# Nine more dummy matmuls at the start, the gate/up weights on ScalarE's DMA queue, and the bias split later in VectorE's order

## The chip, the cores and the metric

One Trainium2 chip, all 8 cores. Each core runs the same program on one of eight batch elements, with no communication between cores. The metric is the device time in microseconds of the slowest core, before: 75.26 us, the median of 3 runs.

## The reference

`L0_attn_x` has the shape (8, 512, 128). For each batch element of 512 tokens by 128 features the block computes a macaron layer:

```python
x = x + 0.5 * ffn(layernorm(x))          # "front"
x = x + attention(layernorm(x))          # 16 query heads in 4 groups, 4 key/value heads of 8, causal
x = x + 0.5 * ffn(layernorm(x))          # "back"

def ffn(x):                              # int32 weights, scaled by 1/127; hidden width 384
    gate = einsum('bsd,hd->bsh', x, wg); up = einsum('bsd,hd->bsh', x, wu)
    return einsum('bsh,dh->bsd', silu(gate) * up, wd)

def attention(x):
    q, k, v = x @ Wq + bq, x @ Wk + bk, x @ Wv + bv
    out = softmax(mask(q k^T / sqrt(8))) v
    return layernorm(out) * ln_g + ln_b, then @ Wo + bo
```

## The kernel before

**Tiles.** A core holds its 512 tokens as four tiles of 128 tokens (numbers 0 to 3). The names in the text are a kind and a tile: `gate.front.3` is the gate product of tile 3 in the first feed-forward part.

**Orders.** Nothing is looped over at run time. Four tables in the source (`PE_ORDER`, `SCALAR_ORDER`, `VECTOR_ORDER`, `POOL_ORDER`) list the steps of each engine, one after the other; each engine executes its list strictly in that order, and each step first waits on the semaphores of what it reads. In `PE_ORDER` the number behind the slash is the PSUM bank.

**The start**, which is the part that the change touches:

- SyncE issues seven loads from one queue, without waits: `load(0)` (tile 0 of x, 64 KB), `load(1)` (the identity and tiles 1 to 3 of x, 256 KB), `wgu` (gate and up weights as int32, 384 KB), `wd` (down weights, 192 KB), `load(2)` (q, k and v weights and biases, 320.5 KB), `packed16` (160 KB), `load(3)` (masks, ln_g, Wo, ln_b, bo, 352.5 KB).
- VectorE takes layernorm statistics of tile 0 when `load(0)` is there, then of tile 1 and 2, which need `load(1)`, and only then normalises tile 0 (`norm.ln1.0`, L562). GpSimd turns each variance into a reciprocal root (`var_eps`, L650, and `power`, L654).
- TensorE runs two dummy matmuls on zeros (`warm`, shown at the helper's line L289; 128x512), then the transposes of the normalised tiles (`turn.ln1`, L315). ScalarE rounds each transpose to f16 (`high`, L465), VectorE takes the remainder (`low`, L567), and TensorE multiplies both parts by the weights (`gate` and `up`, six matmuls of 128 columns each, L289).
- ScalarE converts the weights to f16 (`gate_up_weights`, L449, behind `high.ln1.0` and ahead of `high.ln1.1` in its order), later the masks (`masks`, L461), and behind `tanh.front.3` (L473) the q weights and the down weights (`down_weights`, L453).
- VectorE then does for each tile `gated` (L572, needs tanh), `hmul` (L579, needs up), and after TensorE's `down` (f32, three matmuls of which the trace shows six records) `residual` (L584).
- The k/v bias split is three short VectorE steps: `bkv_high` (L528), `bkv_low` (L533) and `bq_scaled` (L524). They need `load(2)`. TensorE needs `bkv_low` for the first time in `kv.1`, and ScalarE needs `bq_scaled` in `q_high.1`; both are reached after `turn.ln2.1`.

Behind `kv.0` come scores, softmax, the mix with v, the output projection and the second feed-forward part, all unchanged.

Of the kernel before, what the change touches and what calls it, by code (L numbers as in the profile page):

```python
# [37 lines left out]


PE_ORDER = """  # L40
    warm.0/0 warm.1/0 turn.ln1.0/0 turn.ln1.1/1 gate.front.0/0 turn.ln1.3/1 gate.front.1/2 up.front.1/3 gate.front.3/1
    up.front.3/0 up.front.0/2 down.front.1.0/1 turn.ln1.2/0 down.front.3.0/3 down.front.0.0/1 gate.front.2/0 up.front.2/3
    bias.0/1 turn.ln2.1/2 warm.2/4 kv.1/2 q.1/3 turn.ln2.0/0 down.front.2.0/4 kv.0/0 q.0/4 turn.ln2.3/2 q_spread.1/3 q.3/2
    kv.3/5 turn.ln2.2/0 scores.1.0/3 scores.1.1/1 scores.1.2/2 q.2/0 scores.1.3/4 kv.2/6 scores.1.4/4 scores.1.5/3
# [25 lines left out]
"""  # L70
VECTOR_ORDER = """
    stats.ln1.0 aggr.ln1.0 stats.ln1.1 stats.ln1.2 aggr.ln1.1 norm.ln1.0 stats.ln1.3 aggr.ln1.3 norm.ln1.1 low.ln1.0
    norm.ln1.3 low.ln1.1 aggr.ln1.2 bkv_high.0 bkv_low.0 bq_scaled.0 norm.ln1.2 low.ln1.3 gated.front.0 gated.front.1
    hmul.front.1.0 gated.front.3 hmul.front.3.0 hmul.front.0.0 residual.front.1 stats.ln2.1 aggr.ln2.1 low.ln1.2
    residual.front.3 stats.ln2.3 residual.front.0 aggr.ln2.3 norm.ln2.1 stats.ln2.0 aggr.ln2.0 gated.front.2 hmul.front.2.0
    norm.ln2.0 norm.ln2.3 k_low.1 q_low.1 residual.front.2 stats.ln2.2 aggr.ln2.2 v_diag.1 k_low.0 q_low.0 v_diag.0 norm.ln2.2
    wo_g.0 q_low.3 bo_all.0 k_low.3 rmax.1.0 v_diag.3 rmax.1.3 q_low.2 rmax.1.2 k_low.2 rmax.1.5 rmax.1.6 rmax.1.1 rmax.1.7
# [98 lines left out]
def macaron(nc, packed, packed16, wgu, wd, out):  # L176
    with ExitStack() as ctx:
        def sb(name, shape, dt=F32):
            return ctx.enter_context(nc.sbuf_tensor(name, [P] + shape, dt))
# [12 lines left out]
        wgu_i, wd_i = sb("wgu_i", [2 * HIDDEN], I32), sb("wd_i", [HIDDEN], I32)  # L192
# [6 lines left out]
        warm = sb("warm_zeros", [BANK], F16)  # L199
# [10 lines left out]
        high, low = ({n: sb(f"{n}_{part}", [TILES, P], F16) for n in ("ln1", "ln3")} for part in ("high", "low"))  # L210
# [24 lines left out]
        def bank(*step):  # L235
# [6 lines left out]
        consts_loaded, gu_loaded, down_loaded = (ctx.enter_context(nc.semaphore(n)) for n in  # L242
                                                 ("consts_landed", "gate_up_landed", "down_landed"))
# [3 lines left out]
        def after(*step):  # L247

            return done[step[0]], NTH[step]
# [10 lines left out]
        @block.sync  # L260
        def _(sp):
            def load(n):
                a, z = PACK[LOADS[n][0]][0], PACK[LOADS[n][1]][1]
                sp.dma_start(params[:, a:z], packed[:, a:z]).then_inc(loaded[n], 16)  # L264

            load(0)
            load(1)
            sp.dma_start(wgu_i[:, :], wgu).then_inc(gu_loaded, 16)
            sp.dma_start(wd_i[:, :], wd).then_inc(down_loaded, 16)  # L269
            load(2)  # L270
            sp.dma_start(params16[:, :], packed16).then_inc(consts_loaded, 16)
            load(3)
            for i in [s[2] for s in VECTOR if s[:2] == ("residual", "back")]:
                sp.wait_ge(*after("residual", "back", i))
                sp.dma_start(out[P * i:P * i + P, :], y[:, i, :]).then_inc(stored, 16)
            sp.wait_ge(stored, 16 * TILES)

        @block.tensor
        def _(pe):
# [20 lines left out]
            def wo_mean(_):  # L300

                pe.wait_ge(means_set, 1)
                pe.wait_ge(*after("wo_g", 0))
                return part(begin("wo_mean", 0)[:, 0:D], mean_of[:, :], wo_g[:, :], start=True)
# [138 lines left out]
        @block.scalar  # L443
        def _(act):
            activate, copy = nc.scalar.activation, nc.scalar.copy

            def gate_up_weights(_):
                act.wait_ge(gu_loaded, 16)
                return activate(wgu_s[:, :], wgu_i[:, :], ACT.Copy, scale=WSCALE)  # L449

            def down_weights(_):
                act.wait_ge(down_loaded, 16)
                return activate(wd_s[:, :], wd_i[:, :], ACT.Copy, scale=WSCALE)  # L453
# [64 lines left out]
        def _(dve):  # L518
# [3 lines left out]
            def bq_scaled(_):  # L522
                dve.wait_ge(*load_of("bq"))
                return v.tensor_scalar(bq_s[:, :], par("bq"), QSCALE, None, ALU.mult)  # L524

            def bkv_high(_):
                dve.wait_ge(*load_of("bkv"))
                return v.tensor_copy(bias_rows[:, :], par("bkv"))  # L528
# [222 lines left out]
```

## Time and profile before

| what | value |
|---|---|
| device time, median of 3 runs | 75.26 us (74.78 to 75.58) |
| profiled execution, slowest core (core 5), first to last instruction | 74.1 us |
| profiled execution, all cores | 72.1 to 74.1 us |
| busy on core 5: PE / DVE / ACT / POOL | 62.8 / 53.6 / 39.6 / 21.1 us |
| the chain that ended last, by engine | PE 58%, DVE 14%, DMA 10%, ACT 8% |
| HBM read | 1.77 MB |

The profile gives the profiled execution's own time only as the span of each core; the 1.16 us between the 74.1 us and the median of the runs lie outside the first and last instruction or are run-to-run spread. A row of the timeline reads: start, duration, engine, line, operation, output<-inputs, shape, count, and in brackets how long the engine had been idle and what ended that. Rows of consecutive equal instructions are merged, their count behind the x. The column of the granted clock reads 1.00 in every stretch of this run; which level TensorE ran at can be read from the distance between the starts of its matmuls.

### The profile page before, as it was taken

The page shows a single profiled execution, that of the slowest core. Times are in us where ns is not written, and L with a number is a line of the kernel's source. Part 1 is how long each engine was busy: PE and PEld are TensorE (multiplying, and loading weights), DVE is VectorE, ACT ScalarE, POOL GpSimd, SP SyncE. Part 2 cuts the span into 40 slices and gives each one's busy share as a digit, 9 for nine tenths or more (in the row PEclk, how much of TensorE's full clock was granted, in tenths as well). Part 3 has the DMA queues.
Part 4 walks back from the last instruction along what each step waited for, and adds up shares of the span by engine and source line. Part 5 has one row for each costly group of instructions (what it writes and reads, how often), then busy time and mean ns, then how long its engine had stood idle before and what let it go on. Part 6 is the DMA issues. An engine that isn't in the chain of part 4 may idle for free.

```text
span 74.1 us, 1876 instructions; the slowest of 8 cores (72.1 to 74.1 us)
## 1 busy us (share of the span) xinstructions
PE 62.8 (85%) x704; PEld 43.3 (58%) x704; DVE 53.6 (72%) x151; ACT 39.6 (53%) x93; POOL 21.1 (29%) x53
## 2 busy tenths in 40 slices
PE   3122949999898999999999999998999999968970
PEld 0000829998787676535574536575655786845950
DVE  1264279667877999999989889996686521978960
ACT  6004437013258735764838759559699995521200
POOL 7165500043489589000000000001266620232000
PEclk9999999999999999999999999999999999999999
DMA  0959810000000000000000000000000000000112
GB/s 8 205 141 286 239 77 0 0 0 0 0 4 9 0 0 4 4 0 9 0 0 0 0 0 9 0 0 0 9 0 0 0 9 0 0 0 0 42 31 78
DMA packets 1593, 2.16 MB, mean 29 GB/s; under 512 B 176, under 2 KB 1072, under 8 KB 1584
## 3 DMA queue, kind: packets, MB, share of 16 engines
q1 hardware_dynamic: 1584, 2.03, 11.1%
q8 instruction: 6, 0.10, 0.6%
q14 instruction: 3, 0.02, 0.1%
HBM read 1.77 MB, written 0.26 MB: 27 GB/s over the span
## 4 chain that ended last, share of the span: by engine, by line
PE 58%; DVE 14%; DMA 10%; ACT 8%; issue 3%; SPq 2%; POOL 1%; DVEq 0%
PE banks L289 55%; DMA params<-packed 10%; DVE m_part L608 7%; ACT probs L505 6%; PE banks L315 3%; PE banks L430 1%; SPq L264 1%; DVE attended L624 1%; POOL inner_rstd L654 1%; DVE back_hu L579 1%; DVE ln_low L567 1%; DVE rden L619 1%; ACT ln_turned L469 1%; ACT ln_high L465 1%; SPq L269 1%
## 5 line engine op out<-in xcount | busy, mean ns | idle before, releaser
L505 ACT ACTIVATE probs<-banks 128x512 f32<-128x512 f32 x36 | 19.5, 606 | 5.5 <-PE banks L289 5.4
L608 DVE TENSOR_REDUCE m_part<-banks 128x4 f16<-128x512 f32 (+3 forms) x36 | 20.6, 620 | 0.9 <-PE banks L289 0.6
L289 PE MATMUL banks<-k_diag,q_rows 128*128 128x512 f16 (+3 forms) x40 | 11.6, 349 | 0.1
L289 PE MATMUL banks<-q_rows,k_diag 128*128 128x512 f16 (+1 forms) x40 | 11.4, 359 | 0.1
L289 PE MATMUL banks<-probs,v_diag 128*32 128x128 f32 (+1 forms) x320 | 11.2, 267 | 0.1
L289 PE MATMUL banks<-ln_high,wgu_s 128*128 128x128 f16 x48 | 8.1, 252 | 2.8 <-DVE ln_low L567 1.4
L289 PEld LDWEIGHTS banks<-probs,v_diag 128*32 128x32 f32 x320 | 7.3, 109 | 4.2 <-issue 2.2
L650 POOL TENSOR_SCALAR inner_var<-inner_mv 128x1 f32<-128x1 f32 x4 | 0.9, 218 | 28.6 <-DVE inner_mv L557 28.5
L289 PE MATMUL banks<-ln_low,wgu_s 128*128 128x128 f16 x48 | 8.1, 254 | 0.0
L289 PEld LDWEIGHTS banks<-ln_high,wgu_s 128*128 128x128 f16 x48 | 5.5, 115 | 4.2 <-ACT wgu_s L449 1.5
L289 PE MATMUL banks<-masks_b 128*128 128x128 bf16 (+1 forms) x32 | 7.4, 246 | 0.0
L654 POOL TENSOR_TENSOR ln_rstd<-ln_var,neg_half 128x1 f32<-128x1 f32 x12 | 6.8, 568 | 0.9
L315 PE MATMUL banks<-params,ln_xn 128*128 128x128 f32 x12 | 4.2, 347 | 3.3 <-DVE ln_xn L562 3.3
L465 ACT CAST ln_high<-banks 128x128 f16<-128x128 f32 x8 | 2.1, 267 | 8.2 <-PE banks L315 8.2
L650 POOL TENSOR_SCALAR ln_var<-ln_mv 128x1 f32<-128x1 f32 x12 | 2.7, 222 | 13.5 <-DVE ln_mv L557 13.4
L289 PEld LDWEIGHTS banks<-k_diag,q_rows 128*128 128x128 f16 x40 | 3.5, 97 | 4.0 <-issue 2.0
L289 PEld LDWEIGHTS banks<-ln_low,wgu_s 128*128 128x128 f16 x48 | 5.5, 115 | 0.1
L673 POOL TENSOR_TENSOR k_diag<-k_rows,params 128x256 f16<-128x256 f16 x8 | 5.2, 668 | 1.3 <-DVE k_rows L598 1.3
L289 PEld LDWEIGHTS banks<-q_rows,k_diag 128*128 128x128 f16 x40 | 3.6, 97 | 3.4 <-ACT probs L505 0.4
L289 PE MATMUL banks<-wd_s,front_hu 128*128 128x128 f32 x24 | 5.1, 382 | 0.0
L567 DVE TENSOR_TENSOR ln_low<-banks,ln_high 128x128 f16<-128x128 f32 x8 | 2.3, 285 | 3.8 <-ACT ln_high L465 3.8
L289 PEld LDWEIGHTS banks<-wd_s,front_hu 128*128 128x128 f32 x24 | 4.7, 293 | 0.2 <-issue 0.2
(81 smaller groups left out, 102.0 us busy)
## 6 DMA issues: line engine op xcount, KB each, us to landing
wgu_i<-wgu SPq DMA_DIRECT2D x1, 384.0 KB, 5.0
params<-packed SPq DMA_DIRECT2D x1, 352.5 KB, 7.4
params<-packed SPq DMA_DIRECT2D x1, 320.5 KB, 7.1
params<-packed SPq DMA_DIRECT2D x1, 256.0 KB, 2.8
out<-y SPq DMA_DIRECT2D x4, 64.0 KB, 1.6
wd_i<-wd SPq DMA_DIRECT2D x1, 192.0 KB, 6.0
params<-packed SPq DMA_DIRECT2D x1, 160.0 KB, 7.0
params<-packed SPq DMA_DIRECT2D x1, 64.0 KB, 1.9
```

Of the source, the lines that this page charges most:

```text
L264: sp.dma_start(params[:, a:z], packed[:, a:z]).then_inc(loaded[n], 16)
L269: sp.dma_start(wd_i[:, :], wd).then_inc(down_loaded, 16)
L289: return mm(ps, w, x, start=start, stop=True, skip_group_check=True)
L315: return nc.tensor.transpose(begin("turn", name, i)[:, 0:P], rows, par("ident"))
L430: last = nc.tensor.transpose(ps[:, a, :, :], mixed[:, i, P * a:P * a + P], par("ident"))
L465: return copy(high[name][:, i, :], bank("turn", name, i)[:, 0:P])
L505: return activate(probs[i][:, e, :], bank("logits", i, e), ACT.Exp)
L567: return v.tensor_tensor(low[name][:, i, :], bank("turn", name, i)[:, 0:P], high[name][:, i, :], ALU.subtract)
L608: return v.tensor_reduce(o, bank("scores", i, c)[:, 0:ROWS * (z - a)].rearrange("p (a u b k) -> p a b u k", a=PAIRS, b=IN_PAIR, k=KB), AX. ...
L650: return g_.tensor_scalar(ln[name]["var"][:, i:i + 1], ln[name]["mv"][:, i, 1:2], EPS, None, ALU.add)
L654: return g_.tensor_tensor(ln[name]["rstd"][:, i:i + 1], ln[name]["var"][:, i:i + 1], neg_half[:, :], ALU.pow)
L673: last = g_.tensor_tensor(k_diag[:, a, u, :, :], k_rows[:, u, :].unsqueeze(2).to_broadcast(shape), heads[:, a, :, :].unsqueeze(1).to_broad ...
```

## The change

Four edits:

1. `PE_ORDER`: seven more dummy matmuls ahead of the first transpose, one between the first and the second, one behind the second. A dummy waits for nothing but the zeroed tile, and what follows it in its bank doesn't wait for it.
2. `VECTOR_ORDER`: the three steps of the bias split move from ahead of `norm.ln1.2` to ahead of `residual.front.1`.
3. The load of `wgu` leaves SyncE's queue,
4. and ScalarE issues it as its first instruction.

```diff
 PE_ORDER = """
-    warm.0/0 warm.1/0 turn.ln1.0/0 turn.ln1.1/1 gate.front.0/0 turn.ln1.3/1 gate.front.1/2 up.front.1/3 gate.front.3/1
+    warm.0/0 warm.1/0 warm.8/0 warm.9/0 warm.10/0 warm.11/0 warm.12/0 warm.13/0 warm.14/0 turn.ln1.0/0 warm.15/2 turn.ln1.1/1
+    warm.16/2 gate.front.0/0 turn.ln1.3/1 gate.front.1/2 up.front.1/3 gate.front.3/1
...
-    norm.ln1.3 low.ln1.1 aggr.ln1.2 bkv_high.0 bkv_low.0 bq_scaled.0 norm.ln1.2 low.ln1.3 gated.front.0 gated.front.1
-    hmul.front.1.0 gated.front.3 hmul.front.3.0 hmul.front.0.0 residual.front.1 stats.ln2.1 aggr.ln2.1 low.ln1.2
+    norm.ln1.3 low.ln1.1 aggr.ln1.2 norm.ln1.2 low.ln1.3 gated.front.0 gated.front.1
+    hmul.front.1.0 gated.front.3 hmul.front.3.0 hmul.front.0.0 bkv_high.0 bkv_low.0 bq_scaled.0 residual.front.1 stats.ln2.1 aggr.ln2.1 low.ln1.2
...
             load(1)
-            sp.dma_start(wgu_i[:, :], wgu).then_inc(gu_loaded, 16)
             sp.dma_start(wd_i[:, :], wd).then_inc(down_loaded, 16)
...
             activate, copy = nc.scalar.activation, nc.scalar.copy
+            act.dma_start(wgu_i[:, :], wgu).then_inc(gu_loaded, 16)
```

VectorE, from the remainder of tile 1 to the first residual, before:

```order
L567 TENSOR_TENSOR ln1_low<-banks,ln1_high 128x128 [waits high_done]
L557 BN_AGGR ln1_mv<-ln1_bn 128x2 [waits stats_done]
L528 CAST bias_rows<-params 128x128 [waits load2_landed]
L533 TENSOR_TENSOR bias_rows<-params,bias_rows 32x128 [waits bkv_high_done]
L524 TENSOR_SCALAR bq_s<-params 128x1 [waits load2_landed]
L562 TENSOR_SCALAR ln1_xn<-params,ln1_mv,ln1_rstd 128x128 [waits power_done]
L567 TENSOR_TENSOR ln1_low<-banks,ln1_high 128x128 [waits high_done]
L572 SCALAR_TENSOR_TENSOR front_h<-front_th,banks 128x384 [waits tanh_done] x2
L579 TENSOR_TENSOR front_hu<-front_h,banks 128x384 [waits gated_done,up_done]
L572 SCALAR_TENSOR_TENSOR front_h<-front_th,banks 128x384 [waits tanh_done]
L579 TENSOR_TENSOR front_hu<-front_h,banks 128x384 [waits gated_done,up_done] x2
L584 SCALAR_TENSOR_TENSOR x_front<-banks,params 128x128 [waits down_done]
```

The same stretch after:

```order
L568 TENSOR_TENSOR ln1_low<-banks,ln1_high 128x128 [waits high_done]
L558 BN_AGGR ln1_mv<-ln1_bn 128x2 [waits stats_done]
L563 TENSOR_SCALAR ln1_xn<-params,ln1_mv,ln1_rstd 128x128 [waits power_done]
L568 TENSOR_TENSOR ln1_low<-banks,ln1_high 128x128 [waits high_done]
L573 SCALAR_TENSOR_TENSOR front_h<-front_th,banks 128x384 [waits tanh_done] x2
L580 TENSOR_TENSOR front_hu<-front_h,banks 128x384 [waits gated_done,up_done]
L573 SCALAR_TENSOR_TENSOR front_h<-front_th,banks 128x384 [waits tanh_done]
L580 TENSOR_TENSOR front_hu<-front_h,banks 128x384 [waits gated_done,up_done] x2
L529 CAST bias_rows<-params 128x128 [waits load2_landed]
L534 TENSOR_TENSOR bias_rows<-params,bias_rows 32x128 [waits bkv_high_done]
L525 TENSOR_SCALAR bq_s<-params 128x1 [waits load2_landed]
L585 SCALAR_TENSOR_TENSOR x_front<-banks,params 128x128 [waits down_done]
```

The wait for `load(2)` no longer stands ahead of tile 2's normalisation and tile 3's remainder; the three steps now stand directly ahead of the first residual.

TensorE, its first instructions (without the weight loads), before:

```order
L289 MATMUL banks<-warm_zeros 128x512 [waits warm_zeroed] x2
L315 MATMUL banks<-params,ln1_xn 128x128 [waits norm_done,load1_landed]
L315 MATMUL banks<-params,ln1_xn 128x128 [waits norm_done]
L289 MATMUL banks<-ln1_high,wgu_s 128x128 [waits low_done,gate_up_weights_done]
L289 MATMUL banks<-ln1_low,wgu_s 128x128
```

After:

```order
L289 MATMUL banks<-warm_zeros 128x512 [waits warm_zeroed] x9
L315 MATMUL banks<-params,ln1_xn 128x128 [waits norm_done,load1_landed]
L289 MATMUL banks<-warm_zeros 128x512 [waits warm_zeroed]
L315 MATMUL banks<-params,ln1_xn 128x128 [waits norm_done]
L289 MATMUL banks<-warm_zeros 128x512 [waits warm_zeroed]
L289 MATMUL banks<-ln1_high,wgu_s 128x128 [waits low_done,gate_up_weights_done]
L289 MATMUL banks<-ln1_low,wgu_s 128x128
```

Nine dummies stand ahead of the first transpose where there were two, and one behind each of the first two transposes.

SyncE's issues before:

```order
L264 DMA params<-packed 128x128
L264 DMA params<-packed 128x512
L268 DMA wgu_i<-wgu 128x768
L269 DMA wd_i<-wd 128x384
L264 DMA params<-packed 128x641
```

and ScalarE's first instructions after:

```order
L446 DMA wgu_i<-wgu 128x768
L466 ACT_TABLE_LOAD
L466 CAST ln1_high<-banks 128x128 [waits turn_done]
L450 ACTIVATE wgu_s<-wgu_i 128x768 [waits gate_up_landed]
L466 CAST ln1_high<-banks 128x128 [waits turn_done] x2
```

The weights' load stands third on SyncE before, and first on ScalarE after, ahead of the table load; on SyncE everything behind it moves up by one place.

## Rows read from the trace of the kernel before

**Rows 1.** Spans and granted clock of three cores.

```profile
core 1: 72.1 us, clock 1.000
...
core 5: 74.1 us, clock 1.000
...
core 7: 72.5 us, clock 1.000
```

**Rows 2.** Timeline of TensorE on core 5, the slowest.

```profile
1.18 1.03 PE L289 MATMUL banks<-warm_zeros 128*128 128x512 f16 x2 [1.18 <-DVE warm_zeros L520]
4.91 0.45 PE L315 MATMUL banks<-params,ln_xn 128*128 128x128 f32 x1 [2.70 <-DVE ln_xn L562]
...
11.00 0.26 PE L289 MATMUL banks<-ln_high,wgu_s 128*128 128x128 f16 x1 [1.10 <-DVE ln_low L567]
...
13.06 1.62 PE L289 MATMUL banks<-wd_s,front_hu 128*128 128x128 f32 x6
...
14.68 2.61 PE L289 MATMUL banks<-wd_s,front_hu 128*128 128x128 f32 x12
...
20.99 0.32 PE L289 MATMUL banks<-params,bias_rows 128*128 128x384 f16 x1
```

**Rows 3.** Timeline of TensorE on core 1, one of the fastest.

```profile
8.05 0.29 PE L289 MATMUL banks<-ln_high,wgu_s 128*128 128x128 f16 x1
...
11.78 0.22 PE L289 MATMUL banks<-ln_high,wgu_s 128*128 128x128 f16 x1
...
12.91 0.91 PE L289 MATMUL banks<-wd_s,front_hu 128*128 128x128 f32 x6 [0.52 <-ACT wd_s L453]
...
13.76 1.51 PE L289 MATMUL banks<-wd_s,front_hu 128*128 128x128 f32 x12
...
19.07 0.32 PE L289 MATMUL banks<-params,bias_rows 128*128 128x384 f16 x1
```

**Rows 4.** Timeline of VectorE on core 1.

```profile
5.55 0.49 DVE L553 BATCH_NORM_STATS2 ln_bn<-params 128x6 f32<-128x128 f32 x2 [2.03 <-DMA params<-packed]
...
8.34 0.29 DVE L567 TENSOR_TENSOR ln_low<-banks,ln_high 128x128 f16<-128x128 f32 x1
...
12.21 0.56 DVE L572 SCALAR_TENSOR_TENSOR front_h<-front_th,banks 128x384 f32<-128x384 f32 x1
...
13.85 0.29 DVE L584 SCALAR_TENSOR_TENSOR x_front<-banks,params 128x128 f32<-128x128 f32 x1
```

**Rows 5.** Timeline of core 5, the other engines.

```profile
1.64 0.42 SPq L268 DMA_DIRECT2D wgu_i<-wgu  x1
...
6.69 0.84 ACT L449 ACTIVATE wgu_s<-wgu_i 128x768 f16<-128x768 int32 x1 [1.03 <-DMA wgu_i<-wgu]
...
7.72 0.29 DVE L567 TENSOR_TENSOR ln_low<-banks,ln_high 128x128 f16<-128x128 f32 x1 [0.94 <-ACT ln_high L465]
...
8.49 0.57 POOL L654 TENSOR_TENSOR ln_rstd<-ln_var,neg_half 128x1 f32<-128x1 f32 x1
...
9.67 0.23 DVE L528 CAST bias_rows<-params 128x128 f16<-128x128 f32 x1 [1.57 <-DMA params<-packed]
...
10.32 0.34 DVE L562 TENSOR_SCALAR ln_xn<-params,ln_mv,ln_rstd 128x128 f32<-128x128 f32 x1
...
10.93 0.46 ACT L461 CAST masks_b<-params 128x320 bf16<-128x320 f32 x1 [1.14 <-DMA params<-packed]
...
11.83 0.49 ACT L473 ACTIVATE front_th<-banks 128x384 f32<-128x384 f32 x1 [0.45 <-PE banks L289]
...
12.36 0.55 DVE L572 SCALAR_TENSOR_TENSOR front_h<-front_th,banks 128x384 f32<-128x384 f32 x1
```

**Rows 6.** ScalarE on core 7: the wait for the gate/up weights.

```profile
7.59 0.84 ACT L449 ACTIVATE wgu_s<-wgu_i 128x768 f16<-128x768 int32 x1 [1.83 <-DMA wgu_i<-wgu]
```

**Rows 7.** DMA issues of core 5: size, microseconds from issue to landing.

```profile
params<-packed SPq DMA_DIRECT2D x1, 352.5 KB, 7.4
...
params<-packed SPq DMA_DIRECT2D x1, 256.0 KB, 2.8
```

## The prediction

> **What bounds the kernel now.** I read the spans of all cores first, since the metric is the slowest core. They differ by 2.0 us: core 5 takes 74.1 us, core 1 72.1 us [rows 1]. Then I looked for the point from which all cores are alike. The bias matmul of `kv.0` starts at 20.99 us on core 5 and at 19.07 us on core 1 [rows 2, 3]; to the end it is 53.1 and 53.0 us. So everything that separates the cores, and everything that this change touches, lies in the first 20 us; behind it the programs run in step, and a microsecond gained before `kv.0` is a microsecond of span.
>
> What separates them there is TensorE's clock. The six records of `down.front.1` take 1.62 us on core 5 and 0.91 us on core 1; the next twelve take 2.61 us on core 5 and 1.51 us on core 1 [rows 2, 3]. On core 1 matmuls of 128 columns go from a duration of 0.29 us to 0.22 us by 11.78 us [rows 3]: that is the step from the 1.2 GHz level to the 2.4 GHz level. It came after work that had begun at 8.05 us, with one short hole. On core 5, with a hole of 1.10 us ahead of 11.00 us [rows 2], it came only near 17 us. The granted clock of the rows reads 1.000 for both [rows 1], so the durations have to tell it.
>
> The second thing is a chain through VectorE. On core 5 it stands still for 1.57 us for the third parameter load, because `bkv_high` is next in its order; `norm.ln1.2` follows only at 10.32 us, though its reciprocal root was ready at 8.49 + 0.57 = 9.06 us [rows 5]. TensorE's hole of 1.10 us hangs on that [rows 2].
>
> **The model: when `gated.front.3` starts.** On core 1 `gated.front.3` starts at 12.21 us and `residual.front.1` at 13.85 us, VectorE working without a break in between [rows 4]; its span is 72.1 us [rows 1]. So on a core with the fast clock, span = start of `gated.front.3` + 59.9 us. Three terms can set that start, once the bias split has left:
>
> - The load of x. Core 1 took its statistics at 5.55 us, when the second load was there, and the remainder of tile 1 at 8.34 us [rows 4], 2.79 us later. From that remainder to the root of tile 2 it is 9.06 - 7.72 = 1.34 us, and from `norm.ln1.2` to `gated.front.3` 12.36 - 10.32 = 2.04 us, with 0.04 us between [rows 5]. Sum: landing + 6.21 us.
> - The weights. On core 5 the conversion starts at 6.69 us and the remainder at 7.72 us, 1.03 us later [rows 5]; with the 3.42 us above: landing + 4.45 us. On core 7, where it starts at 7.59 us [rows 6], this gives 12.04 us.
> - The masks. ScalarE copies them at 10.93 us for 0.46 us, tanh of tile 3 takes 0.49 us [rows 5]: landing + 0.95 us = 11.88 us, at most 0.1 us less for overlap.
>
> **The bias split moved** (VectorE). Its wait costs nothing in the new place: the load is there at 9.67 us, the steps are reached near 13.7 us. Gain: core 5's 12.36 us becomes the largest of the three terms. Cost: the three steps took 10.32 - 9.67 = 0.65 us [rows 5], and now stand directly ahead of `residual.front.1`. Queued behind them are that residual, its statistics (GpSimd and `turn.ln2.1` wait for them) and the remainder of tile 2 (`gate.front.2` waits). On core 1 VectorE had no slack there, so I charge all 0.65 us: span = `gated.front.3` + 60.55 us. What waits for the split itself comes behind `turn.ln2.1`, over 2 us later, and sees nothing of it.
>
> **The gate/up load on ScalarE's queue.** ScalarE's issue takes about SyncE's 0.42 us [rows 5]; its table load moves back by that and is hidden, as ScalarE has nothing to do until the first transpose. SyncE's four issues behind it move up by 0.42 us. The weights no longer queue behind x, which takes their term below the others on cores like 7. The price is on the second load: it took 2.8 us on core 5 [rows 7] and landed just before 5.55 us on core 1 [rows 4], both with the weights behind it; now 384 KB travel beside it. From below: nothing changes, or it gains, and it lands at 4.0 us (1.2 + 2.8). From above: x and the weights land together when all three loads are through, which before was 6.69 to 7.59 us [rows 5, 6], less 0.4 us for the earlier issue: 6.3 to 7.2 us. I take 5.9 us for the slowest core, between the slow landings of now and the lower edge of that bound, because the early loads are small and partly ahead. So the first term is 5.9 + 6.21 = 12.11 us; the masks give 11.5 to 11.9 us and don't bind.
>
> The Trainium skill, "DMA: Bandwidth & Descriptors", section "Issuing engines are not separate DMA queues", says that transfers issued by several engines run on the same 16 DMA engines and interleave, so that a second issuer saves no more than the issuing time. By that rule this part is worth 0.42 us to the later loads and takes bandwidth from x; its outcome is the second rival below. No row of before has two issuers at once, so the trace does not say yet.
>
> **The dummies.** Two took 1.03 us including the tail of the last, from 1.18 us [rows 2]; seven more at about 0.43 us each (an estimate: 512 columns at 1.2 GHz) end at about 5.1 us. The first transpose started at 4.91 us on core 5 [rows 2], where the second load was early, so they delay nothing by more than 0.2 us. The one behind each transpose fits in while the next tile is normalised, and before `gate.front.0`, which waits for the weights' conversion; at most 0.1 us there, and `gate.front.3` waits for VectorE anyway. The benefit: 3.9 us of unbroken work, about as much as core 1 had done before its clock rose (8.05 to 11.7 us), so some cores will be fast from about 5 us. Others will not, but without the hole before `gate.front.3` they work from about 8.4 us on nearly without a break and should rise by 12 to 14 us. That is soon enough: only `down.front.1` and what follows is long on TensorE, and VectorE, now 0.65 us later, covers the rest. Core 7 rose near 14 us and had 72.5 us [rows 1]. So I count the whole clock term of core 5: 20.99 - 19.07 = 1.92 us, less the 0.15 us by which its `gated.front.3` was later, 1.77 us.
>
> **The sum.** Span of the slowest core: 12.11 + 60.55 = 72.66 us, against 74.1 us. The same by parts on core 5: -1.77 (clock), -0.25 (12.36 to 12.11), +0.65 (split), -1.37 us in all, 72.7 us. The median of the runs stands 1.16 us above the profiled span; with that on top: **73.8 us**.
>
> **Rivals.**
>
> 1. The loads gain from two queues: second load at 5.2 us or earlier, masks at about 10.4 us. The first term gives 11.4, the masks 11.3 us: 71.95 us, 73.1 us of device time. For it: on core 5 nothing that is waited for landed between 4.0 and 6.69 us, so there may be room. Against: the same bytes in all.
> 2. The weights hold x back to 6.4 to 7.2 us. The term gives 12.6 to 13.4 us, spans of 73.2 to 74.0 us, device time 74.3 to 75.1 us: the gain of the clock is eaten on the way. For it: equal shares between two queues.
> 3. The dummies don't do what they are for: the clock falls again in the pause of 1 to 2 us behind them and in the new pause before `down.front.1`, or a core misses it altogether and rises after 15 us. It then has up to core 5's 1.77 us again: 72.66 + 0.7 to 1.77 us, device time 74.5 to 75.6 us. Against it: after its rise no core of before fell back, but none had long pauses either. The Trainium skill, "TensorE: Matmul & The Clock Gate", section "HAM oscillation — how this bites in real kernels", warns that waits between bursts of matmuls throttle the clock again; the trace shows the slow start but no such fall.
> 4. Slower: the second load goes fully behind the weights. Loads with others ahead of them took 7.4 us from issue to landing [rows 7]; the second, issued at 1.16 us, would land at 8.56 us: 14.77 + 60.55 = 75.3 us, device time 76.5 us. It decides from a landing of 7.4 us on (no gain) and 8.1 us (1% slower).
>
> **How the numbers follow.** Forecast (landing 5.3 to 6.3 us, clock up in time): 0.60, 73.2 to 74.3 us. Rival 1: 0.12. Rival 2: 0.14. Rival 3: 0.09. Rival 4: 0.05. About 1% is what a measurement of this kernel can tell from no change, 0.75 us. Faster than 74.5 us: forecast, rival 1 and a third of rival 2, 0.77. Slower than 76.0 us: rival 4, 0.04 to 0.05. The rest, 0.18, is within 1%. The range runs from rival 1's 73.0 us to 74.8 us; above it lie the upper part of rival 2, most of rival 3 and rival 4, together under 0.2.
>
> **What the profile of the changed kernel would show.** `gate.front.3` starts without VectorE's wait for a parameter load ahead of `norm.ln1.2`; the three bias steps stand at about 13.8 us with `residual.front.1` directly behind; `down.front.1` takes about 0.9 us on every core; the cores' spans lie within about 1 us; from the bias matmul of `kv.0` to the end it is still 53.05 us. Wrong would be: statistics of tile 1 after 6.4 us on a core, twelve f32 records in more than 2 us, or a slack of VectorE ahead of `residual.front.1`, which would make the 0.65 us smaller.

## The result and the profile after

The changed kernel takes 77.09 us (median of 4 runs, 77.03 to 77.23) against 75.42 us for the kernel before on the same chip: ratio 1.0273, 95% interval 1.0197 to 1.0349. It is slower; forecast were 73.8 us. A second set of 4 runs (e5_full below) gave 77.09 us again, against 75.76 us for the kernel before: ratio 1.0162. Ratios and intervals, here and below, are worked out from the runs in the fast state alone (in the slow one the cores of one die run at a lower clock and later), so a ratio is not exactly the quotient of the two medians, and the profiles of e9_after_x and e13_one_queue are not of such a run.

Spans and granted clock of the slowest and the fastest core, to be held against [rows 1]:

```profile
core 0: 75.2 us, clock 0.955
...
core 3: 73.6 us, clock 0.954
```

All cores are late: the fastest takes 73.6 us, where it was 72.1. Core 0 is read below. VectorE (what ended the idle time before an instruction stands in brackets), to be held against [rows 4]:

```profile
4.50 0.29 DVE L554 BATCH_NORM_STATS2 ln_bn<-params 128x6 f32<-128x128 f32 x1 [3.38 <-DMA params<-packed]
...
8.38 0.49 DVE L554 BATCH_NORM_STATS2 ln_bn<-params 128x6 f32<-128x128 f32 x2 [3.38 <-DMA params<-packed]
...
12.54 0.35 DVE L563 TENSOR_SCALAR ln_xn<-params,ln_mv,ln_rstd 128x128 f32<-128x128 f32 x1 [1.00 <-POOL ln_rstd L655]
...
14.60 0.55 DVE L573 SCALAR_TENSOR_TENSOR front_h<-front_th,banks 128x384 f32<-128x384 f32 x1
...
16.18 0.22 DVE L529 CAST bias_rows<-params 128x128 f16<-128x128 f32 x1
16.44 0.28 DVE L534 TENSOR_TENSOR bias_rows<-params,bias_rows 32x128 f16<-32x128 f32 x1
16.75 0.15 DVE L525 TENSOR_SCALAR bq_s<-params 128x1 f32<-128x1 f32 x1
16.82 0.28 DVE L585 SCALAR_TENSOR_TENSOR x_front<-banks,params 128x128 f32<-128x128 f32 x1
```

The second load (tiles 1 to 3 of x) is waited for until 8.38 us; over the cores of this and the second profile of the kernel that is 6.63 to 8.38 us, where the kernel before had 3.97 to 5.59 us. `gated.front.3` starts at 14.60 us. The wait for the third load is gone from ahead of `norm.ln1.2`, and the split stands directly ahead of the residual. The DMA issues of core 0, size and time from issue to landing, against [rows 7]:

```profile
wgu_i<-wgu ACTq DMA_DIRECT2D x1, 384.0 KB, 4.2
...
params<-packed SPq DMA_DIRECT2D x1, 256.0 KB, 7.2
```

The chain of waits of core 0 has that load as its first large piece (start, duration):

```profile
1.15 7.21 DMA params<-packed
```

ScalarE of core 0:

```profile
0.72 0.40 ACTq L446 DMA_DIRECT2D wgu_i<-wgu  x1
...
9.98 0.85 ACT L450 ACTIVATE wgu_s<-wgu_i 128x768 f16<-128x768 int32 x1
```

The weights were there at 4.9 us (0.72 + 4.2) and are converted at 9.98 us: they are early by 5 us, and x is late. The swap could be read in the trace of before, which has SyncE's first two issues, ahead of the weights', in one row, and ScalarE free from the same moment (core 0 of the kernel before):

```profile
0.73 0.86 SPq L264 DMA_DIRECT2D params<-packed  x2
```

```profile
0.72 1.28 ACT L465 ACT_TABLE_LOAD   x1 [0.72 <-PEq L745]
```

An instruction put first on ScalarE starts at 0.72 us; the load of x, second on SyncE, starts near 1.16 us. So "first on the other queue" means issued ahead of x, not beside it. That x then also lands behind what was issued ahead of it on another queue, no row of before shows; the experiments below do. TensorE of core 0, against [rows 2] and [rows 3]:

```profile
1.18 3.86 PE L289 MATMUL banks<-warm_zeros 128*128 128x512 f16 x9 [1.18 <-DVE warm_zeros L521]
9.33 0.45 PE L315 MATMUL banks<-params,ln_xn 128*128 128x128 f32 x1 [4.29 <-DVE ln_xn L563]
...
15.29 0.91 PE L289 MATMUL banks<-wd_s,front_hu 128*128 128x128 f32 x6
```

And its busy time and granted clock in stretches of core 0 (columns: stretch, its length, busy time and count for PE, PE's weight loads, DVE, ACT, POOL, then PE's clock, the DMA share and GB/s):

```profile
6.00:8.00 2.00, 0.00 (x0) 0.00 (x0) 0.00 (x0) 0.00 (x0) 0.00 (x0) 1.00 0.97 208
8.00:10.00 2.00, 0.67 (x2) 0.21 (x2) 1.23 (x7) 0.19 (x2) 0.88 (x3) 0.54 0.54 203
...
12.00:14.00 2.00, 2.00 (x21) 1.92 (x20) 1.46 (x4) 1.48 (x4) 0.75 (x2) 0.50 0.00 0
14.00:16.00 2.00, 1.93 (x19) 1.78 (x17) 1.79 (x5) 1.10 (x3) 0.00 (x0) 0.75 0.00 0
```

From 6 to 8 us TensorE, VectorE, ScalarE and GpSimd stand still and the DMA engines are 97% busy. TensorE has nothing between the dummies and 9.33 us; its clock falls to the 1.2 GHz level in that pause (granted clock 0.54 from 8 to 10 us), and is back at 2.4 GHz for `down.front.1` (0.91 us). The clock is not what is slow here.

### The profile page after: what moved, and what is told of

It reads as the page before. It is cut to its first block, busy times and chain, and to the rows that moved or that the text cites. A ratio compares the mean times of both kernels' runs of the same rounds, so it can differ in the third digit from the quotient of the medians.

```text
span 75.2 us, 1894 instructions; the slowest of 8 cores (73.6 to 75.2 us)
## 1 busy us (share of the span) xinstructions
PE 64.5 (86%) x713; PEld 42.8 (57%) x713; DVE 53.3 (71%) x151; ACT 39.4 (52%) x93; POOL 21.3 (28%) x53
## 3 DMA queue, kind: packets, MB, share of 16 engines
HBM read 1.77 MB, written 0.26 MB: 27 GB/s over the span
## 4 chain that ended last, share of the span: by engine, by line
PE 57%; DVE 15%; DMA 10%; ACT 8%; issue 4%; POOL 2%; SPq 0%; DVEq 0%
PE banks L289 53%; DMA params<-packed 10%; DVE m_part L609 7%; ACT probs L506 6%; PE banks L315 3%; PE banks L430 1%; DVE ln_bn L554 1%; DVE front_hu L580 1%; DVE attended L625 1%; POOL ln_rstd L655 1%; POOL inner_rstd L655 1%; DVE back_hu L580 1%; DVE rden L620 1%; ACT ln_turned L470 1%; ACT ln_high L466 1%
## 5 line engine op out<-in xcount | busy, mean ns | idle before, releaser
L289 PE MATMUL banks<-warm_zeros 128*128 128x512 f16 x17 | 7.2, 533 | 1.2 <-DVE warm_zeros L521 1.2
L554 DVE BATCH_NORM_STATS2 ln_bn<-params 128x6 f32<-128x128 f32 x4 | 1.1, 288 | 6.8 <-DMA params<-packed 6.8
L315 PEld LDWEIGHTS banks<-params,ln_xn 128*128 128x128 f32 x12 | 1.9, 154 | 6.2 <-DMA params<-packed 5.0
```

The source lines that it names most:

```text
L289: return mm(ps, w, x, start=start, stop=True, skip_group_check=True)
L315: return nc.tensor.transpose(begin("turn", name, i)[:, 0:P], rows, par("ident"))
L554: return v.bn_stats(ln[name]["bn"][:, i, :], source[name](i))
```

## The experiments

The theory from the trace: **order of issue.** The weights are issued ahead of x and so land ahead of it. Its rivals: that the two queues as such disturb each other, and that another part of the change makes the loss. Times are medians; "before" is the kernel before, run beside it on the same chip.

### The parts of the change

**e1_bias**: the bias split moved, nothing else.

```diff
-    norm.ln1.3 low.ln1.1 aggr.ln1.2 bkv_high.0 bkv_low.0 bq_scaled.0 norm.ln1.2 low.ln1.3 gated.front.0 gated.front.1
+    norm.ln1.3 low.ln1.1 aggr.ln1.2 norm.ln1.2 low.ln1.3 gated.front.0 gated.front.1
-    hmul.front.1.0 gated.front.3 hmul.front.3.0 hmul.front.0.0 residual.front.1 stats.ln2.1 aggr.ln2.1 low.ln1.2
+    hmul.front.1.0 gated.front.3 hmul.front.3.0 hmul.front.0.0 bkv_high.0 bkv_low.0 bq_scaled.0 residual.front.1 stats.ln2.1 aggr.ln2.1 low.ln1.2
```

> The kernel before with the bias split moved, alone. Theory (x held up by the gate/up load is the whole loss; the rest of the forecast holds): start of gated.front.3 = the largest of second load + 6.21, weights + 4.45, masks + 0.95, span = that + 60.55 us. With the landings of before (second load 4.0 to 5.6, weights 6.7 to 7.7, masks 10.7 to 10.9 us) this is 11.8 to 12.2 us and 72.3 to 72.7 us per core; the hole of 1.1 us in TensorE ahead of gate.front.3 shrinks under 0.5 us, so the clock rises by about 14 us on every core. Device time 0.5 to 1.0 us under the kernel before. Rival (the move itself costs: its 0.65 us ahead of the residual outweighs the hole): device time equal to or up to 0.7 us above before.

Measured: 74.56 us, before 75.95, ratio 0.9838 (0.9791 to 0.9885); spans 72.1 to 72.5 us. Core 5:

```profile
12.00 0.55 DVE L572 SCALAR_TENSOR_TENSOR front_h<-front_th,banks 128x384 f32<-128x384 f32 x1
...
13.59 0.22 DVE L528 CAST bias_rows<-params 128x128 f16<-128x128 f32 x1
...
14.23 0.28 DVE L584 SCALAR_TENSOR_TENSOR x_front<-banks,params 128x128 f32<-128x128 f32 x1
```

12.00 + 60.55 = 72.55 us against a span of 72.5: the model with the exposed 0.65 us holds. `down.front.1` takes 0.91 us on six cores, 1.00 and 1.09 us on the others. So the clock term is won by this move alone: without the wait ahead of `norm.ln1.2` TensorE has no hole ahead of `gate.front.3`.

**e2_dummies**: the nine added dummies, nothing else.

```diff
-    warm.0/0 warm.1/0 turn.ln1.0/0 turn.ln1.1/1 gate.front.0/0 ...
+    warm.0/0 warm.1/0 warm.8/0 ... warm.14/0 turn.ln1.0/0 warm.15/2 turn.ln1.1/1 warm.16/2 gate.front.0/0 ...
```

> The kernel before with the nine dummies, alone. Theory: some cores have the fast clock from about 5 us, the others are as before, with the hole ahead of gate.front.3 still there; the slowest core keeps a slow clock in down.front.1, so the time is within 0.5 us of before, rather below. Rival (the clock rises with the dummies and falls in the pause, and comes back later than it does without dummies): slower by 0.3 us or more, with a granted clock of 0.5 in the rows of the first 14 us.

Measured: 75.72 us (12 runs), before 75.95, ratio 0.9954 (0.9919 to 0.9988). TensorE of core 0, and two stretches of it:

```profile
10.91 0.22 PE L289 MATMUL banks<-ln_high,wgu_s 128*128 128x128 f16 x1 [1.54 <-DVE ln_low L567]
...
12.96 1.62 PE L289 MATMUL banks<-wd_s,front_hu 128*128 128x128 f32 x6 [0.63 <-DVE front_h L572]
14.59 2.15 PE L289 MATMUL banks<-wd_s,front_hu 128*128 128x128 f32 x12
```

```profile
11.00:13.00 2.00, 1.37 (x19) 1.00 (x18) 1.78 (x5) 1.50 (x4) 0.00 (x0) 0.88 0.00 0
13.00:15.00 2.00, 2.00 (x9) 2.00 (x10) 1.28 (x4) 0.17 (x1) 0.00 (x0) 0.50 0.00 0
```

The dummies lift the clock early, and it falls again: on cores 0, 3 and 5 at 12.5 to 13.2 us, behind the old hole, and on core 4 at 10.0 us, so that `down.front` runs at the low level again on these four. That is the prediction's third rival. It is common where the bias split still makes the hole; without it single cores show it too (core 5 of e4_bias_dummies and of e7_x_scalar, with 1.36 and 1.61 us for `down.front.1`). The Trainium skill, "TensorE: Matmul & The Clock Gate", section "HAM oscillation — how this bites in real kernels", warns of waits between bursts of matmuls. The traces agree in this: in the changed kernel the clock falls at 8.2 us, in the pause from 5.04 to 9.33 us, and here, on core 0, it falls at 12.5 us, 1.6 us after a wait of 1.54 us had ended.

**e3_queue**: the load on ScalarE's queue, nothing else.

```diff
-            sp.dma_start(wgu_i[:, :], wgu).then_inc(gu_loaded, 16)
...
+            act.dma_start(wgu_i[:, :], wgu).then_inc(gu_loaded, 16)
```

> The kernel before with the gate/up load issued by ScalarE, alone. Theory: the second load lands at 6.9 to 8.4 us as in the changed kernel, gated.front.3 starts 6.2 us later, without the 0.65 us of the split behind it: spans of 73.5 to 74.5 us on cores with the fast clock, more where the clock is late; device time 0.5 to 2 us above before. Rival (the delay of x comes only together with the other parts, for instance through the dummies): second load at 4 to 5.6 us and a time within 0.3 us of before or below.

Measured: 76.89 us, before 75.95, ratio 1.0113 (1.0069 to 1.0157). The second load lands at 6.54 to 8.68 us. Core 1:

```profile
8.68 0.49 DVE L553 BATCH_NORM_STATS2 ln_bn<-params 128x6 f32<-128x128 f32 x2 [2.94 <-DMA params<-packed]
...
11.76 0.19 DVE L528 CAST bias_rows<-params 128x128 f16<-128x128 f32 x1
...
14.89 0.55 DVE L572 SCALAR_TENSOR_TENSOR front_h<-front_th,banks 128x384 f32<-128x384 f32 x1
```

This part alone costs 0.9 us and makes the late landing. It explains why the parts don't add up (-1.4, -0.2 and +0.9 us alone, +1.3 to +1.7 us together): with x this late the third load is there when VectorE reaches the split, which then fits into the wait for tile 2's root. 8.68 + 6.21 = 14.89 us, with the split in its old place. So under the late load the old place is free, and the new one costs its 0.65 us. The late load also leaves the other cores without the hole: `down.front.1` takes 0.91 us on six of the eight, 1.18 and 1.23 us on cores 5 and 1.

**e4_bias_dummies**: the changed kernel with the load of the weights back in third place on SyncE.

```diff
+            sp.dma_start(wgu_i[:, :], wgu).then_inc(gu_loaded, 16)
...
-            act.dma_start(wgu_i[:, :], wgu).then_inc(gu_loaded, 16)
```

> The changed kernel with the gate/up load back on SyncE's queue, third. Theory (only the queue loses): spans of 72.3 to 72.8 us on all cores, device time 0.7 to 1.2 us under before and 2.3 to 2.9 us under the changed kernel; it equals or beats the bias move alone. Rival (the pause behind the dummies brings the clock down and it comes back late): slower than the bias move alone by 0.3 us or more, with granted clocks of 0.5.

Measured: 74.86 us, before 75.95, ratio 0.9871 (0.9824 to 0.9918). That it equals or beats e1_bias did not come: its median is 0.3 us above, though the intervals overlap. The load's place accounts for 77.09 - 74.86 = 2.2 us in the whole change (the two medians are from different chips). The two loads on core 1, for the comparison with e13_one_queue below:

```profile
wgu_i<-wgu SPq DMA_DIRECT2D x1, 384.0 KB, 5.3
...
params<-packed SPq DMA_DIRECT2D x1, 256.0 KB, 4.1
```

### Order or queue

**e5_full**: the changed kernel again, beside the next three.

> The changed kernel itself again, beside the next three. From the runs so far: the second load at 6.9 to 8.4 us, slowest span 75.2 us, 77.0 to 77.2 us; 1 to 2.5% above before.

Measured: 77.09 us, before 75.76, ratio 1.0162 (1.0126 to 1.0199).

**e6_late**: the weights still from ScalarE, but after the second load has landed.

```diff
+            act.wait_ge(loaded[1], 16)
             act.dma_start(wgu_i[:, :], wgu).then_inc(gu_loaded, 16)
```

> The changed kernel, but ScalarE waits for the second load (identity and tiles 1 to 3 of x) before it issues the gate/up load. Theory (the weights' packets go ahead of x's on the DMA engines): the second load lands at 4 to 5.2 us again, the weights 2.5 to 3.5 us behind it at 6.9 to 8.2 us, gated.front.3 at 11.7 to 12.6 us, spans of 72.3 to 73.2 us, device time 74.2 to 75.1 us. Rival (a queue of ScalarE's own is slow or SyncE's becomes slow by its presence, whatever travels): the second load still lands after 6 us, or the weights need over 4.5 us, device time above 76 us.

Measured: 78.41 us, before 75.76, ratio 1.0330 (1.0294 to 1.0366). The theory's numbers missed, and the rival's (weights over 4.5 us, time above 76 us) came. The second load is on time again, its last packet at 4.8 to 5.6 us, but now the weights are last (ScalarE, core 0):

```profile
5.12 0.38 ACTq L447 DMA_DIRECT2D wgu_i<-wgu  x1
...
11.42 0.84 ACT L451 ACTIVATE wgu_s<-wgu_i 128x768 f16<-128x768 int32 x1 [4.34 <-DMA wgu_i<-wgu]
```

The weights' first packet comes at 6.9 to 7.4 us and their last at 10.0 to 11.1 us, on every core behind the last packet of all that SyncE had issued (9.1 to 10.2 us), own queue or not. That ScalarE's queue is slow as such does not fit the changed kernel, where the same load needed 3.5 to 5.3 us. The model's term for the weights holds: 11.42 + 4.45 = 15.87 us, `gated.front.3` starts at 15.88 us.

**e7_x_scalar**: the mirror. x goes first on ScalarE's queue, the weights stay on SyncE's, next to tile 0; split and dummies as changed.

```diff
             load(0)
-            load(1)
+            sp.dma_start(wgu_i[:, :], wgu).then_inc(gu_loaded, 16)
...
-            act.dma_start(wgu_i[:, :], wgu).then_inc(gu_loaded, 16)
+            a1, z1 = PACK[LOADS[1][0]][0], PACK[LOADS[1][1]][1]
+            act.dma_start(params[:, a1:z1], packed[:, a1:z1]).then_inc(loaded[1], 16)
```

> Bias split and dummies as in the changed kernel, the gate/up load third on SyncE's queue as before, but the second load (x) issued by ScalarE. Theory (what ScalarE issues goes ahead of what stands in SyncE's queue): the second load lands at 3.3 to 4.5 us on all cores, the weights at 6.7 to 7.7 us as before, masks 10.6 to 10.9 us; device time 74.0 to 74.6 us, at most 0.4 us better than without it, since weights and masks then set the pace. Rival (both queues share, and one lagging DMA engine holds up the last packets whichever queue they are in): the second load at 5 us or later on some cores and device time equal to or above the kernel with bias and dummies alone (74.9 us).

Measured: 74.45 us, before 75.76, ratio 0.9817 (0.9757 to 0.9877). Core 0:

```profile
wgu_i<-wgu SPq DMA_DIRECT2D x1, 384.0 KB, 5.6
...
params<-packed ACTq DMA_DIRECT2D x1, 256.0 KB, 3.2
```

Two queues at work, and x lands at 3.4 to 4.9 us by its packets (3.3 to 4.5 us were expected).

**e9_after_x**: the weights issued 0.45 us later from ScalarE.

```diff
+            act.wait_ge(zeroed, 1)
             act.dma_start(wgu_i[:, :], wgu).then_inc(gu_loaded, 16)
```

> The changed kernel, with one wait more: ScalarE issues the load of the gate/up weights only when VectorE has zeroed the dummies' tile (about 1.2 us), so 0.45 us later than in the changed kernel (0.72 us) and just behind the second load, which SyncE issues at 1.15 us. Theory 'order of issue' (whichever queue: what is issued first is transferred first): the second load lands at 4.0 to 5.7 us as in the kernel before, the weights at 6.2 to 7.4 us, gated.front.3 starts at 11.4 to 12.0 us, spans 72.0 to 72.6 us, device time 73.9 to 74.6 us. Rival 'a second queue takes its share': the two still travel side by side from two queues, the second load lands at 6.5 us or later, gated.front.3 from 12.7 us on, device time 75.1 us or more.

Measured: 77.81 us, before 76.00, ratio 1.0276 (1.0207 to 1.0345). The issue came at 1.15 us, the same moment as SyncE's of x, not behind it, so this is a tie and not the order that was meant. Core 3:

```profile
wgu_i<-wgu ACTq DMA_DIRECT2D x1, 384.0 KB, 7.3
...
params<-packed SPq DMA_DIRECT2D x1, 256.0 KB, 7.6
```

Both land late: by their packets the weights at 6.0 to 8.5 us, x at 6.8 to 8.8 us (on cores 0 to 3 alone 6.2 to 8.1 and 7.0 to 8.5 us). On every core the weights' first packet comes ahead of x's, by 0.2 to 0.9 us. For a tie the expectation of "order of issue" was wrong and that of the rival right.

**e10_after_x0**: the weights issued when tile 0 has landed.

```diff
+            act.wait_ge(loaded[0], 16)
             act.dma_start(wgu_i[:, :], wgu).then_inc(gu_loaded, 16)
```

> The changed kernel, with ScalarE waiting for the first load (tile 0 of x, landing near 2.6 us) before it issues the weights: issue at about 2.7 us, behind the second load, the down weights and the third load, about beside the 160 KB load and ahead of the last one. Theory 'order of issue': the second load lands at 4.0 to 5.7 us, the weights at 8 to 10 us, between the places of e9 (6.2 to 7.4) and of e6_late (10.1 to 11.1), gated.front.3 = that + 4.45 us = 12.5 to 14.5 us, device time 74.9 to 76.9 us. Rival 'a second queue takes its share': on a queue of its own the weights pass what waits on SyncE's, and land by 7.2 us; gated.front.3 by 12.0 us, device time below 74.6 us.

Measured: 78.01 us, before 76.00, ratio 1.0269 (1.0184 to 1.0353). ScalarE, core 0:

```profile
2.76 0.37 ACTq L447 DMA_DIRECT2D wgu_i<-wgu  x1
...
10.69 0.84 ACT L451 ACTIVATE wgu_s<-wgu_i 128x768 f16<-128x768 int32 x1 [3.80 <-DMA wgu_i<-wgu]
```

x is on time (last packet at 3.5 to 5.7 us). The weights land at 9.7 to 10.6 us, as if in SyncE's queue at the place where they were issued: on every core ahead of `load(3)`, which SyncE issued 0.3 to 0.5 us later (10.6 to 10.9 us), and within 0.8 us of the 160 KB load, issued at 2.6 us (9.2 to 10.1 us). That is even later than the 8 to 10 us expected, and so is the time (74.9 to 76.9 us expected). The rival (7.2 us at the latest) falls.

**e13_one_queue**: no second queue at all, but the order of the changed kernel.

```diff
             load(0)
+            sp.dma_start(wgu_i[:, :], wgu).then_inc(gu_loaded, 16)
             load(1)
...
-            act.dma_start(wgu_i[:, :], wgu).then_inc(gu_loaded, 16)
```

> The changed kernel with all loads on SyncE's queue again, but in the order that its landings had: load(0), the gate/up weights, load(1), and the rest. Theory 'the order does it' (384 KB ahead of x): the weights land at 4.0 to 5.5 us, the second load at 6.3 to 7.6 us, gated.front.3 starts at 12.5 to 13.8 us, device time 74.9 to 76.3 us, clearly above the 74.4 to 74.9 us of the same kernel with x ahead. Rival 'two queues do it' (the transfers get in each other's way only when they come from two queues): the second load lands by 6.0 us, and the device time is 74.0 to 74.8 us.

Measured: 77.97 us, before 75.98, ratio 1.0244 (1.0176 to 1.0311). One of its four executions, the profiled one, had a single core (2) at 311.6 us and stays out of the ratio; the other three have a median of 77.84 us. The rows are of core 1 of the profiled execution:

```profile
wgu_i<-wgu SPq DMA_DIRECT2D x1, 384.0 KB, 4.3
...
params<-packed SPq DMA_DIRECT2D x1, 256.0 KB, 6.2
```

Issued at 1.62 us, x is there at 7.8 us, on the other cores at 7.5 to 8.6 us by its packets. One queue and the wrong order lose the same 2% as two queues. e4_bias_dummies differs from this run in nothing but the order of these two issues, and has 74.86 us: 3.0 us for the order alone, with x landing on core 1 4.1 us after its issue there and 6.2 us here. Order is the cause, shown by leaving the second queue out.

### A version that beats both

**e8_split_pool**: the kernel before with the split as three steps of GpSimd, behind `spread.1`, and nothing else.

```diff
-    norm.ln1.3 low.ln1.1 aggr.ln1.2 bkv_high.0 bkv_low.0 bq_scaled.0 norm.ln1.2 low.ln1.3 gated.front.0 gated.front.1
+    norm.ln1.3 low.ln1.1 aggr.ln1.2 norm.ln1.2 low.ln1.3 gated.front.0 gated.front.1
...
-    power.ln1.2 spread.1
+    power.ln1.2 spread.1 bkv_high.0 bkv_low.0 bq_scaled.0
```

> The kernel before with the three steps of the bias split on GpSimd, behind spread.1, instead of on VectorE; no dummies, loads as before. Theory (in its new place the split costs the path all of its 0.65 us): spans 0.4 to 0.65 us below those of the bias move alone, 71.7 to 72.2 us, device time 73.7 to 74.1 us. Rival (something else, for example down.front or the clock, is as late as the residual): within 0.2 us of the bias move alone (74.56 us).

Measured: 74.31 us, before 75.76, ratio 0.9789 (0.9742 to 0.9836). Core 0 has `gated.front.3` at 11.55 us and a span of 71.5 us: the 0.65 us are gone from the model (its span less that start is 59.9 us, in e1_bias 60.5 us). The time is only 0.25 us below e1_bias, within the noise of the two, and misses the 73.7 to 74.1 us expected. On cores 2, 3 and 7 the residual then waits 0.46 to 0.68 us for TensorE, whose clock is late there (slowest span 72.7 us).

**e11_all**: split on GpSimd, dummies, and x on ScalarE's queue. The edits are those of e8_split_pool, e2_dummies and e7_x_scalar.

> Three parts together: the dummies, the bias split on GpSimd behind spread.1 (not in front of the first residual on VectorE), and of the loads only the second (x) on ScalarE's queue, with the weights next on SyncE's. By the model the second load (3.5 to 4.9 us) gives a term of at most 11.1 us, the weights (6.4 to 7.4 us) 10.9 to 11.9 us, the masks 11.1 to 11.6 us; without the split on VectorE, span = gated.front.3 + 59.9 us: 71.0 to 71.9 us, device time (+1.87 us) 72.9 to 73.8 us, 0.65 us below e7_x_scalar. Rival: the 0.65 us comes back as GpSimd's steps for the second layernorm start later or TensorE's down.front.1 is the later one anyway: 74.1 us or more, as e7_x_scalar.

Measured: 74.77 us, before 76.00, ratio 0.9844 (0.9779 to 0.9909): the rival's side. Seven cores lie at 70.8 to 71.4 us, core 5 at 72.9 us. There ScalarE waits 1.42 us for the masks, `tanh.front.3` is late, TensorE has a hole and its clock falls:

```profile
12.04 1.61 PE L288 MATMUL banks<-wd_s,front_hu 128*128 128x128 f32 x6 [1.33 <-ACT wd_s L454]
...
13.65 2.37 PE L288 MATMUL banks<-wd_s,front_hu 128*128 128x128 f32 x12
```

**e12_masks**: e11_all with the masks' copy behind the down weights' conversion.

```diff
-... tanh.front.1 masks.0 tanh.front.3 q_weights.0
-    down_weights.0 high.ln1.2
+... tanh.front.1 tanh.front.3 q_weights.0
+    down_weights.0 masks.0 high.ln1.2
```

> As e11_all, with ScalarE's copy of the masks moved from ahead of tanh.front.3 to behind the down weights' conversion, where ScalarE stands idle. If the masks' landing + 0.95 us is the latest of the three terms on most cores (11.3 us on cores 2 to 7 of e7_x_scalar), gated.front.3 comes 0.1 to 0.4 us earlier on those and the slowest core, which its weights set, gains 0 to 0.2 us: 72.8 to 73.7 us. If the copy now delays the rounding of tile 2 (high.ln1.2) or the scores, it is 0.1 to 0.5 us slower than e11_all.

Measured: **73.66 us**, before 76.00, ratio 0.9713 (0.9646 to 0.9780), the fastest together with e14_no_dummies. Core 0:

```profile
12.05 0.91 PE L288 MATMUL banks<-wd_s,front_hu 128*128 128x128 f32 x6 [0.63 <-DVE front_h L560]
...
11.36 0.55 DVE L560 SCALAR_TENSOR_TENSOR front_h<-front_th,banks 128x384 f32<-128x384 f32 x1
...
12.99 0.29 DVE L572 SCALAR_TENSOR_TENSOR x_front<-banks,params 128x128 f32<-128x128 f32 x1
```

11.36 + 59.9 = 71.3 us, its span. Moving one copy of 0.46 us gave 1.1 us, where 0 to 0.2 us had been expected from the slowest core's own terms. By the two profiles the rest is TensorE's clock: the hole in front of `down.front.1`, 1.33 us on the slowest core of e11_all, is at most 0.64 us here. One profile of each does not prove it, and on core 1 the clock is late here too.

**e14_no_dummies**: e12_masks without the added dummies.

> The fastest version (e12_masks) without the nine added dummies. If they matter: TensorE is still at its lower level at down.front.1 on some cores, residual.front.1 waits 0.5 to 0.7 us for it there and the residuals behind it more, device time 74.0 to 74.9 us. If they don't: as e12_masks, 73.4 to 73.9 us.

Measured: 73.74 us, before 75.98, ratio 0.9707 (0.9647 to 0.9768). The dummies are worth nothing here either. The residual waits 0.26 to 0.68 us for TensorE on four cores, and the slowest span is 71.8 us; with the dummies the slowest core (1, 72.2 us) has such a wait too (0.53 us). They move the clock's late rise to other cores and don't remove it.

**e15_sync_only**: e12_masks with x back on SyncE's queue, so all seven loads on one queue in the order of the kernel before.

> The fastest version (e12_masks) with the second load back on SyncE's queue, so all loads on one queue in the order of the kernel before. The second load then lands at 4.0 to 5.7 us instead of 3.3 to 4.9 us, a term of at most 11.9 us beside that of the weights (at most 11.9 us). Theory 'only the order counts': same time as e12_masks within 0.3 us, 73.4 to 74.0 us. Rival 'the second queue brings something': 74.1 us or more, the weights landing 0.2 to 0.5 us later.

Measured: 74.31 us, before 75.98, ratio 0.9784 (0.9728 to 0.9839), 0.6 us above the two-queue versions. The intervals overlap, but every run here (74.22 us and more) is slower than every run of e12_masks and e14_no_dummies (74.05 us at most). By its numbers this is the rival's side: over 74.1 us, and the weights' last packets 0.2 us later in the mean than in e12_masks. The statistics of tile 1 start at 4.1 to 5.5 us, and the weights' conversion at 6.85 to 7.36 us, where e12_masks has 6.54 to 7.24 us: some 0.2 us by the model, and the rest lies on cores 1 and 6, the slowest: on core 1 the clock was late (1.62 us for `down.front.1`), on core 6 later work. So the second queue seems to bring something, and how much of the 0.6 us is its own is open. The Trainium skill, "DMA: Bandwidth & Descriptors", section "Issuing engines are not separate DMA queues", holds that a second issuer saves only the issuing time. The traces agree for the weights: from e4_bias_dummies to e7_x_scalar their last packets come 0.3 us earlier in the mean over the cores, less than one issue of 0.42 us. x gains 1.0 us there, but in exchange with tile 0, which lands at 3.4 to 5.0 us instead of 2.6 to 2.8.

## Why the prediction was wrong

**The model** held. Core 0: 8.38 + 6.21 = 14.59 us, measured 14.60; + 60.55 = 75.15 us, span 75.2. Of the prediction's own signs of being wrong one was there, on all eight cores: statistics of tile 1 after 6.4 us.

**The second load** is the step that failed: "I take 5.9 us for the slowest core, ... because the early loads are small and partly ahead". It landed at 8.38 us, 2.48 us later, and beyond the upper bound of 7.2 us as well. The weights did not travel beside x but ahead of it: half of their packets were through at 3.1 to 3.7 us, and x's first packet came at 3.1 to 3.8 us. e13_one_queue, which forces this order on one queue, gives the same loss. The bound assumed that x and weights land together when the three loads are through; in the trace half of x's 128 packets are through by 4.1 to 4.7 us, but the last eight (a sixteenth) end at 6.5 to 8.1 us, while bytes of later loads already move. Before, the last of the three loads was the weights' (last packets at 6.3 to 7.3 us), where the model has 1.76 us more room (6.21 against 4.45); x had a tail too, of up to 2.0 us, but it ended at 3.6 to 5.2 us. The order exchanged the two loads.

**The fourth rival** is what happened: forecast 8.56 us for the landing, 75.3 us for the span and 76.5 us of device time, measured 8.38, 75.2 and 77.09. It had a chance of 0.05. It deserved more, because who issues first could be read; that the landings follow this order across two queues could not. That its landing came so close is luck in part: its 7.4 us are those of `load(3)`, with 1376.5 KB ahead, and x had 448 KB ahead.

**From span to device time** 1.16 us were taken; every profiled execution since shows 1.76 to 1.98 us (1.86 for the changed kernel: 77.06 against 75.2). So the 74.1 us of the profile probably belonged to an execution slower than the median of 75.26 us: 74.1 + 1.86 = 75.96 us, and the fourth run of the kernel before has 75.93 us. This term is 0.7 us of the 3.29 us missed; the load's is 2.48.

**The clock term** of 1.77 us was taken as won, and was: `down.front.1` takes 0.91 us on core 0. But it was ascribed in part to the dummies, and e1_bias shows that the split's move wins it alone; e14_no_dummies shows nothing for the dummies. With x as late as here, most cores have no hole in any case (e3_queue).

**The bias split** was right in both signs: 0.65 us exposed (e1_bias), and gone from the path by the rows once it leaves VectorE (e8_split_pool). That its old place becomes free when x is late (e3_queue) was not seen.

**The masks** were right in size (landing + 0.95 us; 0.88 us on four cores of e7_x_scalar) but judged harmless, since only their own term was weighed and not the hole that they put in front of TensorE (e11_all).

## What to carry to other kernels

Before moving a load to another engine's queue, write down the time at which each engine can issue and sort all loads by it: the landings here followed that one list, whichever queue they stood in, and two issues at the same moment made both late (e9_after_x). The load with the longest chain behind it belongs at the head, and an idle engine's queue is for that load, not for a bulky one that has time. Where a clock depends on holes in TensorE's work, look for what makes the hole; filling the time ahead of it gained 0.2 us by itself (e2_dummies) and nothing beside the other parts (e4_bias_dummies, e14_no_dummies).

## What was not expected of the hardware

- A load on an empty second queue does not pass what the first queue holds: issued at 2.76 us, the 384 KB had their first packet only at 5.2 to 6.0 us and landed at 9.7 to 10.6 us (e10_after_x0). With both issues at 1.15 us, both loads landed at 6.0 to 8.8 us (e9_after_x). Why a tie costs both is open.
- The tail: the last eight of 128 packets came up to 3.3 us after the median one, with the DMA engines 97% busy (from 6 to 8 us). Which of the 16 engines lags, and why, the trace does not say.
- The nine dummies ahead of the first transpose took 4.02 us on three cores of the changed kernel and 3.42 to 3.86 us on the other five, where the last of them ran at the 2.4 GHz level. On six of the eight cores the granted clock falls in the pause behind them, from 1.00 to 0.50 between 8 and 9 us on core 0. The column reads 1.00 before that fall even where the spacing of the matmuls shows the 1.2 GHz level.
